# Four groups of the first tile's pairs set between the last ten tables, with other banks and places

## The edit

Groups 0 to 3 come after tables 17, 19, 21 and 23 in the common order, and all near stages of the second tile after tables 18, 20, 22 and 24. Tables 16 to 25 use banks 4 and 7 in turn. Pairs 0 to 7 use banks 0 to 3, later ones the five banks with an offset. Tables 0 to 7 use places 0 to 7 of `g_ring`; tables 8 to 25 share four places, 8 to 11. Each wait is now for the last user of the same bank or place.

```diff
+EARLY_GROUPS = {17: 0, 19: 1, 21: 2, 23: 3}
+EARLY_PAIRS = 2 * len(EARLY_GROUPS)
+MIXING = min(EARLY_GROUPS) - 1
-NEAR_FIRST = {7: (0, "sim0"), 9: (0, "sim1"), 11: (0, "turn"), 13: (0, "count"), 19: (1, "sim0"), 22: (1, "sim1")}
-NEAR_SECOND = {0: "turn", 2: "count"}
+NEAR_FIRST = {7: (0, "sim0"), 9: (0, "sim1"), 11: (0, "turn"), 13: (0, "count"), 18: (1, "sim0"), 20: (1, "sim1"), 22: (1, "turn"), 24: (1, "count")}
+def pair_bank(g):
+    return g % 4 if g < EARLY_PAIRS else (g - EARLY_PAIRS - 1) % Y_BANKS
+def table_bank(n):
+    return TABLE_BANKS[n % 4] if n < MIXING else [4, 7][n % 2]
+def g_place(n):
+    return n if n < EARLY_PAIRS else EARLY_PAIRS + n % 4
+def last_before(place, n):
+    return max((m for m in range(n) if place(m) == place(n)), default=None)
 ...
+        if n in EARLY_GROUPS:
+            items.append(("group", EARLY_GROUPS[n]))
-    for p in range(GROUPS + SUM_LAG + 2):
+    for p in range(len(EARLY_GROUPS), GROUPS + SUM_LAG + 2):
 ...
@@ TensorE, table(n)
-                bank = ps[:, TABLE_BANKS[n % 4], :]
-                if n >= 4:
-                    if summed_on_pe(n - 4):
-                        pe.wait_ge(S["f_lo_ready"], n - 3)
+                bank = ps[:, table_bank(n), :]
+                before = last_before(table_bank, n)
+                if before is not None:
+                    if summed_on_pe(before):
+                        pe.wait_ge(S["f_lo_ready"], before + 1)
                     else:
-                        pe.wait_ge(S["g_summed"], on_vector(n - 4))
+                        pe.wait_ge(S["g_summed"], on_vector(before))
@@ TensorE, pair(g)
-                if g in TABLE_BANKS:
-                    pe.wait_ge(S["f_lo_ready"], F_TABLES)
-                if g >= Y_BANKS:
-                    pe.wait_ge(S["z_even" if g % 2 else "z_odd"], (g - Y_BANKS) // 2 + 1)
+                before = last_before(pair_bank, g)
+                if before is not None:
+                    pe.wait_ge(S["z_odd" if before % 2 else "z_even"], before // 2 + 1)
+                elif pair_bank(g) in TABLE_BANKS:
+                    pe.wait_ge(S["f_lo_ready"], max(n for n in range(F_TABLES) if table_bank(n) == pair_bank(g)) + 1)
@@ GpSimd, table(n)
-                if n >= GR:
-                    pool.wait_ge(S["f_lo_ready"], n - GR + 1)
+                before = last_before(g_place, n)
+                if before is not None:
+                    pool.wait_ge(S["f_lo_ready"], before + 1)
```

More of the change, by code:

```diff
@@ L124, in conv_order @@
             items.append(("near", *NEAR_FIRST[n]))
-    for p in range(GROUPS + SUM_LAG + 2):
+        if n in EARLY_GROUPS:
+            items.append(("group", EARLY_GROUPS[n]))
+    for p in range(len(EARLY_GROUPS), GROUPS + SUM_LAG + 2):
         items.append(("group", p))
-        if p in NEAR_SECOND:
-            items.append(("near", 1, NEAR_SECOND[p]))
         for tile in range(2, TILES):
@@ L295, in build @@
         g_ring = z_ring[:].rearrange("p s u n -> p (s u) n")
-        GR = 2 * ZR
         acc = sb("acc", [P, 2, 2 * C])
@@ L371, in load_block @@
             return x_pix[:, k, :], d["x"][:, k * STRIDE:(k + 1) * STRIDE, :]
-        def pair_bank(g):
-            return g % Y_BANKS
         def sum_of(tile):
@@ L804, in table @@
                     pe.wait_ge(S["g_ready"], n + 1)
-                    ins = mm(bank, ident[:], g_ring[:, n % GR, :], start=False, stop=True)
+                    ins = mm(bank, ident[:], g_ring[:, g_place(n), :], start=False, stop=True)
                 ins.then_inc(S["table_ready"], 1)
@@ L1125, in low @@
                 dve.wait_ge(S["f_hi_ready"], n + 1)
-                src = ps[:, TABLE_BANKS[n % 4], :] if summed_on_pe(n) else g_ring[:, n % GR, :]
+                src = ps[:, table_bank(n), :] if summed_on_pe(n) else g_ring[:, g_place(n), :]
                 V.tensor_tensor(f_lo[:, n // 2, n % 2, :], src, f_hi[:, n // 2, n % 2, :], ALU.subtract).then_inc(S["f_lo_ready"], 1)
@@ L1132, in table @@
                     dve.wait_ge(S["table_ready"], n + 1)
-                    g = g_ring[:, n % GR, :]
-                    V.tensor_tensor(g, g, ps[:, TABLE_BANKS[n % 4], :], ALU.add).then_inc(S["g_summed"], 1)
+                    g = g_ring[:, g_place(n), :]
+                    V.tensor_tensor(g, g, ps[:, table_bank(n), :], ALU.add).then_inc(S["g_summed"], 1)
                 for k in ([n - 1] if n else []) + ([n] if n == F_TABLES - 1 else []):
@@ L1350, in table @@
                     act.wait_ge(S["table_ready"], n + 1)
-                    src = ps[:, TABLE_BANKS[n % 4], :]
+                    src = ps[:, table_bank(n), :]
                 else:
                     act.wait_ge(S["g_summed"], on_vector(n))
-                    src = g_ring[:, n % GR, :]
+                    src = g_ring[:, g_place(n), :]
                 A(f_hi[:, n // 2, n % 2, :], src, ACT.Copy).then_inc(S["f_hi_ready"], 1)
@@ L1520, in table @@
                     src, pat = f_mixed[:, a // 2, :], 3
-                g = g_ring[:, n % GR, :].rearrange("p (o c) -> p o c", o=2)
+                g = g_ring[:, g_place(n), :].rearrange("p (o c) -> p o c", o=2)
                 G.tensor_tensor(g, w_taps[:, 2 * pat:2 * pat + 2, :], src.unsqueeze(1).broadcast_to([P, 2, C]), ALU.mult).then_inc(S["g_ready"], 1)
```

## What the kernel has to compute

```python
x = x + _L0_conv_ref(_gn(x), ...)        # window attention, ends near 140 us
# second part, on feat = _gn(x), 1024 tokens (32 rows t of 32 tokens) by 256 channels
norm = feat / maximum(norm(feat), 1e-12)
A = einsum('bnc,cc,bcm->bnm', norm, W, norm^T).reshape(b, n, t, nd)
top_A = argmax(A, axis=-1)               # for each token: the most alike token of each of the 32 rows
top_feat = local_feat[b, t, top_A]       # gathered rows
y = conv1d(top_feat over t, taps=7, depthwise) + conv_b   # 26 outputs for each token
ln = layernorm(y) * ln_gamma + ln_beta
out = mean(where(ln >= 0, ln, 0.01 * ln), axis=1)         # mean over the 26 outputs
x = x + out
```

## Where the time went without the edit

| | |
|---|---|
| Time, median of 3 | 349.01 us (348.55 to 349.83) |
| The profiled execution | 348.62 us, its span 346.8 us |
| Busy share of the span | PE 91%, VectorE 78%, ScalarE 76%, GpSimd 70% |
| Busy in 180 to 190 us (tables) | PE 10.00 us, VectorE 9.65, ScalarE 4.34, GpSimd 10.00 |
| Busy in 200 to 210 us (first groups) | PE 9.03 us, VectorE 7.98, ScalarE 9.97, GpSimd 3.85 |
| Granted TensorE clock, 170 to 250 us | 1.00 |
| Root of a group on ScalarE (L1393) | 0.30 us |
| Reciprocal of a group on VectorE (L1178) | 173 ns |
| Similarity maximum and comparison on VectorE (L1144, L1149) | 0.69 us each |

### Its profile

How to read it: one execution, slowest core, us unless ns; L and a number is a source line. 1 busy time by engine, 2 the same in 40 slices (tenths; PEclk the granted TensorE clock), 3 DMA queues, 4 the chain that set the end, 5 groups by cost and what they waited for, 6 DMA issues and landing times.

```text
span 346.8 us, 7289 instructions; the slowest of 8 cores (345.7 to 346.8 us)
## 1 busy us (share of the span) xinstructions
PE 314.8 (91%) x2578; PEld 181.3 (52%) x2578; DVE 271.9 (78%) x628; ACT 263.2 (76%) x777; POOL 243.5 (70%) x266
## 2 busy tenths in 40 slices
PE   4998899999999989799999989998999999997864
PEld 3794566666666648694333434444444444353333
DVE  2687896978779655849999789797989888988774
ACT  1247796868668664068644699999999999999992
POOL 6351896658545475949999127878887878787985
PEclk9999999999999999789999999999999999999998
DMA  5451040522304012020000000001000010000000
GB/s 135 140 113 43 4 47 3 89 47 44 58 1 61 3 32 62 0 60 31 2 1 23 0 11 15 16 20 28 15 2 23 16 26 15 24 17 24 15 2 31
DMA packets 9577, 11.25 MB, mean 32 GB/s; under 512 B 1594, under 2 KB 7748, under 8 KB 9540
## 3 DMA queue, kind: packets, MB, share of 16 engines
q1 hardware_dynamic: 8448, 10.17, 13.5%
q10 hardware_dynamic: 1092, 0.61, 0.7%
HBM read 3.69 MB, written 1.06 MB: 14 GB/s over the span
## 4 chain that ended last, share of the span: by engine, by line
PE 46%; ACT 26%; DVE 18%; DMA 4%; issue 3%; POOL 2%; SPq 1%; DVEq 0%
ACT junk L1372 13%; ACT z_ring L1384 8%; PE ps L805 6%; PE ps L490 4%; PE ps L682 4%; PE ps L492 4%; PE ps L491 4%; DVE z_ring L1185 3%; PE ps L618 2%; PE ps L666 2%; PE ps L638 2%; PE ps L801 2%; DMA x_pix<-in_x 2%; PE ps L652 2%; DVE mx L999 2%
## 5 line engine op out<-in xcount | busy, mean ns | idle before, releaser
L1532 POOL TENSOR_TENSOR acc<-z_ring,acc 128x512 f32<-128x512 f32 x69 | 87.9, 1275 | 23.0 <-ACT z_ring L1384 16.6
L1185 DVE SCALAR_TENSOR_TENSOR z_ring<-ps,ssq,rows_bc 128x256 f32<-128x256 f32 x208 | 86.3, 478 | 1.8
L1372 ACT ACTIVATE junk<-ps 128x256 f16<-128x256 f32 x208 | 80.9, 462 | 1.0 <-PE ps L863 0.7
L1384 ACT ACTIVATE z_ring<-z_ring 128x1024 f32<-128x1024 f32 x51 | 58.6, 1155 | 0.0
L1372 ACT ACTIVATION_READ_ACCUMULATOR junk<-ps 128x1 f32 x208 | 57.1, 287 | 0.0
L1465 POOL TENSOR_TENSOR big<-big,rz 128x512 f32<-128x512 f32 (+1 forms) x25 | 25.7, 1026 | 33.0 <-DVE rz L1014 32.6
L860 PE MATMUL ps<-big,ot 128*128 128x512 f16 x104 | 39.5, 380 | 7.1 <-DVE z_ring L1185 7.1
L861 PE MATMUL ps<-big,ot 128*128 128x512 f16 x104 | 39.4, 379 | 0.0
L1268 ACT ACTIVATE big<-ps 64x512 f32<-64x512 f32 x49 | 28.8, 587 | 3.4 <-PE ps L652 3.1
L1522 POOL TENSOR_TENSOR z_ring<-w_taps,feat 128x512 f32<-128x512 f32 x20 | 27.1, 1377 | 5.1 <-ACT feat L1311 5.1
L999 DVE TENSOR_REDUCE mx<-ps 128x8 f32<-128x512 f32 (+1 forms) x25 | 16.8, 671 | 15.7 <-PE ps L618 15.7
(11 more groups left out here) (207 smaller groups left out, 795.5 us busy)
## 6 DMA issues: line engine op xcount, KB each, us to landing
z_ring<-z_ring SPq DMA_DIRECT2D x6, 256.0 KB, 4.1
ot_mix<-ot SPq DMA_DIRECT2D x16, 96.0 KB, 2.1
out<-out_sb SPq DMA_DIRECT2D x8, 128.0 KB, 2.1
feat<-in_w_qkv SPq DMA_DIRECT2D x1, 768.0 KB, 8.7
res_even<-z_ring SPq DMA_DIRECT2D x3, 256.0 KB, 4.0
w_taps<-taps_apart SPq DMA_DIRECT2D x12, 64.0 KB, 3.3
res_odd<-z_ring SPq DMA_DIRECT2D x3, 256.0 KB, 3.9
x_pix<-in_x SPq DMA_DIRECT2D x4, 128.0 KB, 5.4
```

The costliest lines, as they stand in the source:

```text
L1185: last = V.scalar_tensor_tensor(z_ring[:, slot, u, at], ps[:, pair_bank(2 * p + u), at], ssq[:, slot, 2, n:n + 1], rows_bc[:, 0, :], ALU.m ...
L1372: last = A(junk[:, g % 4 * 2 + o, :], ps[:, pair_bank(g), o * C:(o + 1) * C], ACT.Square, accum_out=ssq[:, g // 2 % ZR, 0, n:n + 1])
L1384: A(z, z, ACT.Prelu, alpha=NEG_SLOPE).then_inc(S["l_ready"], 1)
L1532: G.tensor_tensor(acc[:, u, :], *terms, ALU.add).then_inc(S["l_added"], 1)
```

## Forecast, written ahead of the run

ScalarE was taken to set the later stretch's pace, so the start of the fifth group's squares counts: 214.5 us against 205.92, 8.6 us later with nothing given back, forecast 357.2 us, range 351 to 361.

## Timing with the edit

Change in run time: +3.4%.

The changed kernel takes 361.0 us (359.77 to 362.2) against 349.01 us (348.44 to 349.83): a ratio of 1.0341, 95% interval 1.031 to 1.0373, or 11.9 us slower. The profiled execution's span is 359.3 us (core 5; 346.8 before, core 2). The instructions are the same 7289, and so are the busy times of VectorE, ScalarE and GpSimd to within 2 us, so the time went into waits and a slower TensorE. One of the four executions of the kernel with four gaps filled, further down, took 384.88 us with the cores of one die at a lower granted clock (0.86 to 0.90), and its time there is the median of the other three.

The account below looks back on a forecast made before the run.

Parts of the forecast that it names:

- The bound on the gain: Tables ahead of the fifth group: TensorE runs without a gap, so tight packing starts that group only 1.5 us earlier, 347.5 us.
- The chain of waits: Tables 17 to 25: tables wait for low parts behind early groups on VectorE; the fifth group's squares begin 8.6 us later.
- the matmul times, taken at full clock: TensorE behind table 17: six tables of 1.37 us, 32 pair matmuls of 0.22 and other work, 19.6 us in all.
- what the banks do by themselves: Tables from 16 on, in two banks: table 16 waits and starts near 183.0 us instead of 181.5.
- The four places: GpSimd's products: four places delay them by one to two microseconds, which hides behind the same waits.
- Nothing gives it back: Behind the fifth group's squares: everything keeps its pace, so their 8.6 us delay is not given back.

## Afterwards

### Why the prediction was right in direction and short by a third

**The main cause.** The changed kernel is 11.9 us slower (ratio 1.0341, 1.031 to 1.0373) mainly because tables 16 to 25 share two banks. A table then cannot start before VectorE has taken the low part of two tables earlier. With all tables in four banks and the early pairs in two instead of four, and nothing else altered, the kernel took 351.44 us (1.0079, 1.0061 to 1.0097): 9 of the 11.9 us are gone. Of these 9 us, about 2.8 are TensorE's clock, which fell behind the gaps that the waits left, as told below. The two banks hurt where VectorE's low part is late. With VectorE doing its part of each early group two tables later in its own order, on the same two banks, it took 353.58 us (1.0138, 1.0118 to 1.0158), 7 us better. The two gains come to more than the whole loss; that both edits break the same chain (late low part, then waiting table) is how the waits read, and the two edits together were not tried.

**The bound on the gain: not contradicted.** The prediction said that TensorE runs the tables without a gap, and that even a tight packing would bring the fifth group only 1.5 us earlier. The best kernel of this study with early groups was still 0.8% slower than before. No run tested the bound itself.

**The chain of waits: right, nearly to the row.** With small useless matmuls in TensorE's gaps, so that the clock stays at 1.00, the changed kernel's first pairs of groups 0 to 4 start at 185.38, 191.36, 197.50, 204.27 and 212.74 us. The earlier part of that execution runs 0.29 us ahead (table 14's low part starts at 181.99, in the kernel before at 182.28). Shifted by it they are 185.7, 191.7, 197.8, 204.6 and 213.0; the prediction had 185.7, 191.5, 198.2, 204.9 and 213.7. The fifth group's first square is at 214.1, predicted 214.5. The kernel's whole time was 357.53 us, 2.62% or 9.1 us over before; the prediction had 8.2 us more than the measured 349.01. In the changed kernel's trace table 17's low part, whose input was copied by 187.4 us, starts at 192.60, right behind the first group's scalings, and VectorE stood idle for 5.18 us in between. The Trainium skill, "DVE: scalar operands, raw-bit mode, write accounting and state across instructions", section 5 ("Flops that outlive an instruction"), says that VectorE's queue is one in-order queue; the trace agrees.

**The step that failed: the matmul times, taken at full clock.** The prediction's sum had a table at 1.37 us and a pair matmul at 0.22 all the way, with no term for a slower clock. Behind the fifth group's first square it had everything keep its pace; that held from the sixth group on, but the sixth itself lost another 1.26 us in the slow stretch of 216 to 219 us. The gaps that it forecast itself brought the clock down: on the slowest core, after 1.45 us idle ahead of table 16, the granted clock was 0.50 to 0.54 in 183 to 189 us, after 3.5 us idle ahead of the ninth pair 0.51 in 216 to 219 us, and two identity matmuls took 2.07 us instead of 1.12. Filling the gaps took the ratio from 1.0341 to 1.0262, so this missing term is about 2.8 us. It is most of the 3.8 us between the forecast of 357.2 us and the measured 361.0, at the very top of the range; the other 1 us is waits, 9.1 us where the prediction had 8.2. The Trainium skill, "TensorE: Matmul & The Clock Gate", section "Why this matters for your kernels", advises against long idle gaps between bursts of matmuls, because the clock falls back. The trace agrees at the gap of 3.5 us; the gap of 1.45 us is shorter than those that the page warns of, and the clock fell behind it too, so here the measurement decides.

**A weight that the prediction had wrong: what the banks do by themselves.** It named both, the two banks and VectorE's order, but without the early groups in that order it had only one wait for the banks, 1.5 us ahead of table 16. With the banks and places of the change but the order of before, no group among the tables, the kernel took 359.26 us (1.0306, 1.0274 to 1.0339). Its gaps of 1.45 and 2.39 us are only 3.8 us; with them filled it took 353.69 us (1.0153, 1.0132 to 1.0174). So banks and places by themselves bring 5.3 us with the clock kept, of which the trace names 3.8 as waits and leaves 1.5 unnamed, and 5.3 us more by the clock. The parts overlap: 10.6 us for banks and places without early groups, and 11.9 with them.

**The four places: right that they hide, wrong in size.** The prediction had GpSimd's products one to two microseconds late, behind the same waits. In the changed kernel GpSimd waited up to 6.4 us for one place, yet TensorE waited for no product of GpSimd in 176 to 220 us. The kernel with four table banks kept the four places, and TensorE waited 0.5 us for GpSimd in all of 176 to 222 us. Four places with nothing else changed were not tried.

**Nothing gives it back, and nothing adds.** Groups 5 to 51 are later by 12.50 to 12.52 us in the profile, each of them. ScalarE set the pace and kept it; a delay at the head of a full engine's stretch reaches the end whole.

What stays open is the rest of 2.8 us with four table banks. It is no clock: the granted clock was 1.00 in 176 to 222 us. The trace shows TensorE waiting 2.0 us for scalings (two banks for pairs) and 0.9 us for the second tile's one-hot matrix; that these are the 2.8 us is argued, not shown. Counted from table 14's low part, the fifth group's first square comes only 0.9 us later than before, and the sixth group's root 3.05 us later, so most of the rest arises between the two.

### What to carry to other kernels

Before moving work into another engine's idle time, ask which resource the two now share and who frees it: idle ScalarE time was no use here, because the tables' banks were freed by an engine that waits in order behind the moved work. Walk the cycle from one use of a bank to the next by measured durations, and compare it with the pace of before; here that gave the waits within about 1 us. Then price the gaps on TensorE twice, once as waits and once, as a possible loss, as matmuls at half clock behind them.

### What the runs showed of the hardware

A gap of 1.45 us behind a full stretch was enough to bring the clock down, and not on every core. In the changed kernel's execution all eight cores had this gap ahead of table 16. The mean granted clock in 183 to 189 us was 0.52 on core 5, 0.72 or 0.73 on five others, and 1.00 on cores 4 and 6. Core 6 has a span of 353.8 us against 357.1 to 359.3 for the others.

Which gap is followed by a drop differs from core to core. The 2.2 us gap ahead of table 23 left the clock of 204 to 207 us at 1.00 on seven cores of the changed kernel; on core 6, which had kept its clock until then, it was 0.50. With the gaps ahead of table 16 and of the ninth pair filled, the clock of 204 to 207 us was 0.51 to 0.79 on four cores. Which gap pays is not to be read off one core's trace; with all four gaps filled the clock is 1.00 from 177 to 222 us on all eight cores.
